# Cross attention: head dimensions permuted so that stacks, copies and shift rows move in fewer transfers, and GpSimd's list reordered

**Trace summary.** The page is one execution under the profiler, slowest core; times in us unless marked ns, Lnnn a source line. Parts: engine busy times, 40 slices in busy tenths (PEclk is TensorE's granted clock), DMA queues, the critical chain, the costliest instruction groups (busy, mean ns, idle before and its releaser), DMA issues.

```text
span 563.6 us, 17063 instructions
## 1 busy us (share of the span) xinstructions
PE 510.6 (91%) x6481; PEld 427.9 (76%) x6481; DVE 395.5 (70%) x809; ACT 322.2 (57%) x500; POOL 286.2 (51%) x212
## 2 busy tenths in 40 slices
PE   2699998789999999999999999999999885999991
PEld 1466665367888888888888888888888783899991
DVE  4867578866777877878778788778787783434552
ACT  2466575236667667576576575665766562036760
POOL 4495426564774673664745737637552016523331
PEclk9989999879999999999999999999999997799996
DMA  6009004497755746638547467385374337411103
GB/s 251 1 2 322 27 3 101 80 189 173 166 148 129 164 110 163 144 91 189 119 112 164 128 145 163 86 188 128 91 166 95 73 115 271 163 50 50 48 24 121
DMA packets 30976, 69.77 MB, mean 124 GB/s; under 512 B 15148, under 2 KB 19372, under 8 KB 30852
## 3 DMA queue, kind: packets, MB, share of 16 engines
q1 hardware_dynamic: 29752, 66.77, 47.7%
q0 software_dynamic: 1184, 2.44, 1.2%
HBM read 27.88 MB, written 7.82 MB: 63 GB/s over the span
## 4 chain that ended last, share of the span: by engine, by line
PE 66%; SPq 4%; DVE 4%; DMA 3%; ACT 2%; issue 2%; POOL 2%; ACTq 0%; POOLq 0%
PE PS L1812 14%; PE PS L1836 14%; PE PS L1852 14%; PE PS L1999 7%; PE PS L255 5%; PE PS L2013 3%; PE PS L1865 2%; PE PS L1866 2%; PE PS L1867 2%; ACT k_full L269 2%; SPq L1169 1%; PE PS L1873 1%; SPq L1176 1%; PE PS L1861 1%; DVE chunk_max L1488 1%
## 5 line engine op out<-in xcount | busy, mean ns | idle before, releaser
L1488 DVE TENSOR_REDUCE chunk_max<-PS 128x1 f32<-128x500 f32 x336 | 212.4, 672 | 56.4 <-PE PS L1812 56.3
L1376 ACT ACTIVATE P<-PS 125x896 f32<-125x896 f32 x192 | 171.3, 914 | 127.0 <-PE PS L1836 124.8
L1812 PE MATMUL PS<-k_hi,q_block_hi 128*128 128x500 f32 x336 | 131.0, 439 | 4.7 <-DVE chunk_max L1488 2.6
L278 POOL TENSOR_TENSOR k_lo<-k_full,k_hi 128x500 fp32r<-128x500 f32 x48 | 60.5, 1263 | 132.2 <-ACT k_full L269 129.3
L1836 PE MATMUL PS<-q_stack,k_stack 97*125 97x224 f32 x768 | 121.4, 282 | 1.4 <-ACT P L1376 1.2
L1836 PEld LDWEIGHTS PS<-q_stack,k_stack 97*125 97x125 f32 x768 | 109.5, 191 | 15.2 <-ACT P L1376 5.4
L1852 PE MATMUL PS<-P,values 125*32 125x112 f32 x3072 | 83.8, 261 | 0.8 <-issue 0.7
L1852 PEld LDWEIGHTS PS<-P,values 125*32 125x32 f32 x3072 | 72.0, 110 | 15.4 <-issue 9.9
L1812 PEld LDWEIGHTS PS<-k_hi,q_block_hi 128*128 128x128 f32 x336 | 61.8, 194 | 24.4 <-DVE chunk_max L1488 12.3
L255 PE MATMUL PS<-mats,ctxT 128*125 128x128 f32 x384 | 50.9, 277 | 0.0
L255 PEld LDWEIGHTS PS<-mats,ctxT 128*125 128x125 f32 x384 | 48.0, 192 | 1.3 <-issue 0.7
(11 more groups left out here) (205 smaller groups left out, 705.0 us busy)
## 6 DMA issues: line engine op xcount, KB each, us to landing
k_stack<-k_hi SPq DMA_DIRECT2D x128, 187.5 KB, 4.5
ctxT<-ctx_in SPq DMA_DIRECT2D x16, 750.0 KB, 4.3
k_stack<-k_lo SPq DMA_DIRECT2D x64, 187.5 KB, 4.5
slots<-slots_in SPq DMA_DIRECT2D x1, 4615.0 KB
experts<-wgu_in SPq DMA_DIRECT2D x8, 512.0 KB, 6.1
experts<-wd_in SPq DMA_DIRECT2D x8, 256.0 KB, 6.9
q_stack<-neg_rows SPq DMA_DIRECT2D x112, 0.5 KB, 1.7
tokens<-slots SPq DMA_DIRECT2D x21, 65.0 KB, 1.9
```

Source lines behind the costliest of these rows:

```text
L278: nc.gpsimd.tensor_tensor(k_lo[:, j, k], k_full[:, k], k_hi[:, j, k].bitcast(F32), ALU.subtract).then_inc(k_lo_ready, 1)
L1376: nc.scalar.activation(P[:, t % RING, :].rearrange("p (a n) -> p a n", a=2), PS[0:KR, 2 * (t % 2):2 * (t % 2) + 2, 0:HALF], ACT.Exp).then_ ...
L1488: nc.vector.tensor_reduce(out=chunk_max[:, n // KC, n % KC:n % KC + 1], in_=PS[:, max_bank(b, n), 0:KW], axis=AX.X, op=ALU.max).then_inc(m ...
L1812: nc.tensor.matmul(PS[:, max_bank(b, n), 0:KW], q_block_hi[:, j, 128 * t:128 * t + 128], k_hi[:, j, KW * c:KW * c + KW], start=True, stop= ...
```

**Old kernel.**

| | us |
|---|---|
| three runs | 566.9, 568.8, 569.77 (median 568.8) |
| the profiled execution's span | 563.6 |
| TensorE matmul busy | 510.6 (91%) |
| VectorE busy | 395.5 (70%) |
| ScalarE busy | 322.2 (57%) |
| GpSimd busy | 286.2 (51%) |

**Task.**

```python
q = _split_heads(query @ wq.T + bq, B)
k = _split_heads(value @ wk.T + bk, B)
v = _split_heads(value @ wv.T + bv, B)
scale = jnp.sqrt(jnp.asarray(DEPTH, dtype=q.dtype))
scores = jnp.einsum('bhqd,bhkd->bhqk', q, k) / scale
attn = jax.nn.softmax(scores, axis=-1)
ctx = jnp.einsum('bhqk,bhkd->bhqd', attn, v)
ctx = ctx.transpose(0, 2, 1, 3).reshape(B, -1, D_MODEL)
return ctx @ wo.T + bo
```

**Change tried.** The columns of wq and wk (and bq and bk) are permuted on the host, so that partition 4i + g holds row i of group g, and the head mask is permuted in the same way. A stack's 32 destination partitions then take all four groups from 128 source partitions in one transfer: a key stack takes 3 transfers where it took 12, a set of query copies 3 where it took 12 (now with the padding of each batch, 64 columns for 56), and the shift rows of one batch 2 where they took 7. The load of context 2 moves from SyncE's list in the cross attention to its list in the stage before. In GpSimd's list, context 2 is rounded before the rest of the queries is split, and its remainder is taken right after the first query stack. The remainder of the first queries moves from VectorE to GpSimd, and VectorE makes wk_lo after the first batch's maxima and no longer before them.

```diff
-    head = (row[:, None] // DH == np.arange(H)[None, :]) * 1.0
+    head = (GH * (row[:, None] % GROUPS) + row[:, None] // BLOCK == np.arange(H)[None, :]) * 1.0
...
-        STACK_DMAS = 3 * GROUPS
+        STACK_DMAS, SHIFT_DMAS = 3, 2
...
+                    sp.wait_ge(v_projected, KC)
+                    load_ctx(sp, 2, 0)
...
                         for q, part in enumerate((k_hi, k_lo, k_hi)):
-                            for g in range(GROUPS):
-                                sp.dma_start(k_stack[32 * q:32 * q + 32, j, g, :].bitcast(F32),
-                                             part[32 * g:32 * g + 32, j, :].bitcast(F32)).then_inc(stack_loaded[j], 16)
+                            sp.dma_start(k_stack[32 * q:32 * q + 32, j, :, :].bitcast(F32),
+                                         part[:, j, :].bitcast(F32).unsqueeze(1)).then_inc(stack_loaded[j], 16)
...
+                        tokens_of = slice(PITCH * batches.start, PITCH * batches.stop)
                         for q, part in enumerate((q_hi[:, :].bitcast(F32), q_hi[:, :].bitcast(F32), q_all[:, :])):
-                            for g in range(GROUPS):
-                                sp.dma_start(q_copies[32 * q:32 * q + 32, g, batches, :].bitcast(F32),
-                                             part[32 * g:32 * g + 32].rearrange("p (b n) -> p b n", n=PITCH)
-                                             [:, batches, 0:N]).then_inc(loaded, 16)
+                            sp.dma_start(q_copies[32 * q:32 * q + 32, :, batches, :].rearrange("p g b n -> p g (b n)").bitcast(F32),
+                                         part[:, tokens_of].unsqueeze(1)).then_inc(loaded, 16)
...
-                        for r, t in enumerate(range(HALF_TILES[a].start, HALF_TILES[a].stop)):
-                            sp.dma_start(q_stack[SHIFT_ROW:SHIFT_ROW + 1, j, 128 * t:128 * t + 128].bitcast(F32),
-                                         neg_rows[r:r + 1, j, a, :].bitcast(F32)).then_inc(shift_loaded[j], 16)
+                        first, last = HALF_TILES[a].start, HALF_TILES[a].stop
+                        sp.dma_start(q_stack[SHIFT_ROW:SHIFT_ROW + 1, j, 128 * first:128 * last]
+                                     .rearrange("p (r n) -> p r n", n=128).bitcast(F32),
+                                     neg_rows[0:last - first, j, a, :].unsqueeze(1).bitcast(F32)).then_inc(shift_loaded[j], 16)
...
-                    sp.wait_ge(v_projected, KC)
-                    load_ctx(sp, 2, 0)
                     sp.wait_ge(q_rest, 1)
                     load_copies(slice(2, B), copies_loaded)
...
-                    def split_context(b, j, u):
+                    def round_context(b, j, u):
...
+                    def context_rest(b, j):
+
                         pool.wait_ge(ctx_rounded, b - 1)
...
-                    pool.wait_ge(q_first, 1)
+                    own = slice(0, 2 * PITCH)
+                    pool.wait_ge(q_first_rounded, 1)
+                    nc.gpsimd.tensor_tensor(q_all[:, own], q_all[:, own], q_hi[:, own].bitcast(F32), ALU.subtract
+                                            ).then_inc(q_first, 1)
                     blocks(1, 1)
                     split_keys(pool, 1, 1, 0)
+                    round_context(2, 0, 1)
                     pool.wait_ge(q_rounded, 2)
...
                     stack_queries(0, 0)
+                    context_rest(2, 0)
                     nc.gpsimd.tensor_tensor(X[:, :, :], X[:, :, :], ROW["bo"].unsqueeze(1).broadcast_to([128, PAIRS, D]),
                                             ALU.add).then_inc(o_scaled, 1)
...
-                    split_context(2, 0, 1)
...
-                    nc.vector.tensor_tensor(q_all[:, first], q_all[:, first], q_hi[:, first].bitcast(F32), ALU.subtract
-                                            ).then_inc(q_first, 1)
...
+                    take_chunks(0, 0, range(QT7 * KC))
                     dve.wait_ge(wk_split, 1)
                     nc.vector.tensor_tensor(wk_lo[:, :], MAT["wk"], wk_hi[:, :].bitcast(F32), ALU.subtract).then_inc(wk_split, 1)
-                    take_chunks(0, 0, range(QT7 * KC))
```

More of the change, by code:

```diff
@@ L1012, in build @@
             wk_lo = sb2("wk_lo", [128, D], F32R)
-            q_copies = sb2("q_copies", [SHIFT_ROW, GROUPS, B, N], F32R)
+            q_copies = sb2("q_copies", [SHIFT_ROW, GROUPS, B, PITCH], F32R)
             q_stack = sb2("q_stack", [128, 2, HQ], F32R)
@@ L1120, in build @@
             q_first = sem("q_first")
+            q_first_rounded = sem("q_first_rounded")
             q_rest = sem("q_rest")
@@ L1273, in stack_queries @@
                             q_stack[0:SHIFT_ROW, j, :].rearrange("p (g h n) -> p g h n", g=GROUPS, h=GH),
-                            q_copies[:, :, bass.ds(b, 1), :].bitcast(F32).broadcast_to(lay), own, ALU.mult
+                            q_copies[:, :, bass.ds(b, 1), 0:N].bitcast(F32).broadcast_to(lay), own, ALU.mult
                             ).then_inc(q_stacked, 1)
-                    def split_context(b, j, u):
+                    def round_context(b, j, u):
                         pool.wait_ge(ctx_loaded[j], 16 * (u + 1))
@@ L1309, in period @@
                         if exists(b + 3, B):
-                            split_context(b + 3, 1 - j, u + 1 if j == 0 else u + 2)
+                            round_context(b + 3, 1 - j, u + 1 if j == 0 else u + 2)
+                            context_rest(b + 3, 1 - j)
                         if isinstance(b, int) and b == 0:
                             pool.wait_ge(copies_loaded, 16 * STACK_DMAS)
-                    split_context(2, 0, 1)
                     pipelined(pool, period, B)
@@ L1366, in negate_rows @@
                         if a == 0 and later(b, 2):
-                            act.wait_ge(shift_loaded[j], 16 * QT7 * u)
+                            act.wait_ge(shift_loaded[j], 16 * SHIFT_DMAS * u)
                         act.wait_ge(max_turned, 2 * b + a + 1)
@@ L1472, in _ @@
                     step.wait()
-                    step.mark(nc.vector.tensor_copy(q_hi[:, first], q_all[:, first]))
-                    step.wait()
+                    nc.vector.tensor_copy(q_hi[:, first], q_all[:, first]).then_inc(q_first_rounded, 1)
+                    dve.wait_ge(q_first_rounded, 1)
                     for a in range(2):
@@ L1828, in scores @@
                             pe.wait_ge(q_stacked, b + 1)
-                            pe.wait_ge(shift_loaded[j], 16 * QT7 * (u + 1))
+                            pe.wait_ge(shift_loaded[j], 16 * SHIFT_DMAS * (u + 1))
                         if later(b, 1) or t >= 2:
@@ L2047, in lay_out @@
     wo = wo.reshape(4, 128, D)
-    mats = [a["L0_attn_" + n] for n in MATS[:6]] + [a["L0_xattn_" + n].T for n in MATS[6:9]] + list(wo)
+    rank = np.arange(D)
+    turned = DH * (GH * (rank % GROUPS) + rank // BLOCK) + rank // GROUPS % DH
+    mats = ([a["L0_attn_" + n] for n in MATS[:6]] + [a["L0_xattn_" + n].T[:, turned] for n in MATS[6:8]]
+            + [a["L0_xattn_wv"].T] + list(wo))
     mats = np.ascontiguousarray(np.stack(mats, axis=1))
@@ L2052, in lay_out @@
     cols = np.stack([a["L0_attn_ln1_w"], a["L0_attn_ln1_b"], a["L0_attn_ln2_w"], a["L0_attn_ln2_b"],
-                     a["L0_xattn_bq"], a["L0_xattn_bk"],
+                     a["L0_xattn_bq"][turned], a["L0_xattn_bk"][turned],
                      np.repeat(a["L0_attn_tau_t"].reshape(H), DH), np.repeat(a["L0_attn_tau_c"].reshape(CH), CD)], axis=1)
```

**Effect.** Change in run time: +7.7%.

The kernel after the change took 612.67 us (median of 4; 606.82 to 614.63) against 569.25 us before, a ratio of 1.0769 with a 95% interval of 1.073 to 1.0808: 43 us slower where 564.4 us was forecast. The profiled execution's span is 612.5 us, against 563.6.

A forecast was written before the change was run, and what follows sets the result against it. After the start of cross attention TensorE alone was taken to set the pace. In the first period, 2.32 us of wait and 1.7 us of low clock sum to 4.0 us, plus 0.4 us of small waits: 564.4 us, range 562.2 to 567.0.

The forecast's parts named there:

- fewer transfers in the repeated periods should be worth nothing there: Repeated periods of cross attention, from 136 us: TensorE busy 21.69 and 21.93 of 22 us, stacks loaded a period ahead; no gain.
- The strongest other side: Merged 750 KB key stacks land slowly, first scores wait about 0.5 us, 14 times: about 571 us; chance of slower 0.04.
- The sum of 4.0 us at the first period: Start of cross attention: removing the 2.32 us wait before the key projection and 1.7 us of low clock saves 4.0 us.
- the wait of 2.32 us for the first context's remainder: TensorE stood still before the first period's key projection, at 124.28 us; requesting the context earlier, about 88 us, removes 2.32 us.
- 1.7 us of low clock behind it: After that wait, TensorE's 4.75 us of work at clock 0.64 would take about 3.0 us at full clock.
- small waits behind it: First period, after the removed wait: ScalarE and the late second key stack, 0.4 us added to the gain.
- The first scores at about 114 us should not come earlier: First period: TensorE's maximum chunks, paced by VectorE, precede the scores, so their start at about 114 us gains nothing.
- a microsecond of delay with slack: First query copies: the 0.28 us subtraction moved from VectorE to GpSimd delays them by a microsecond, which has slack.

**Why the prediction was wrong.**

The forecast was 564.4 us with a range of 562.2 to 567.0; the change took 612.67 us against 569.25.

**The step that failed: "fewer transfers in the repeated periods should be worth nothing there."** It counted a transfer by its issue (about 0.6 us on SyncE) and had, in its sum, no term for its time on the DMA engines. The main cause of the 43 us is just that time: a merged key stack, three transfers of 750 KB from 128 partitions into 32 neighbouring ones, moved at 107 to 119 GB/s where the 12 small transfers had moved mostly at 200 to 240. A stack then takes 20.2 of a period's 22 us, contexts, copies and shift rows are late behind it, and TensorE, busy for 91% of the span before, waits. Put alone into the kernel before, the merged key stacks took it from 568.98 to 638.55 us; with each stack in 12 transfers again and all else of the change kept, the kernel took 572.92 us.

**Why the rate fell.** Not for the transfers' size, number or source order: with those kept and only the destination rows changed, so that row i of part q (of a stack's three parts) goes to partition 3i + q and no longer to 32q + i, the kernel took 569.8 us and the stacks moved mostly at 180 to 240 GB/s. The packets show the fall: of those of 6,000 bytes, stacks and contexts together, a quarter took 907 ns or more, where that bound was 481 before, and a packet of a context mostly took 229 to 232 there. What the run shows is that the destination rows decide; how they do is not shown.

**The strongest other side named the cause, but its size was wrong.** It was "land so slowly that each period's first scores wait about 0.5 us", 571 us in all, with a chance of 0.04 for a slower kernel. The merged stacks did land slowly, 14.8 us (median) for a transfer of k_hi in the repeated periods. The direct wait there was 0.9 us a period (4.9 us in 130), not far from 0.5, but a repeated period grew by 1.9 us, from 22.3 to 24.2: the clock was also granted at 0.93 and no longer 1.00 in every second stretch of 26 us from 308 to 438 us. And the first periods, which this rival left out, lost 25 us: the first query copies needed 18.77 us to land behind the first key stack, the second batch's shift rows 8.67 us, and after the waits the clock was granted at 0.77 for a stretch of 27.5 us.

**The sum of 4.0 us at the first period was right in its terms, and incomplete.** It was made of the wait of 2.32 us for the first context's remainder and 1.7 us of low clock behind it. With only the order of the lists changed, both were gone (the clock was granted at 1.00 where it had been 0.64), and 4.1 us gained when the first values were weighed. The remainder was ready at 114.4 us, later than the 111 to 112 forecast and still ahead of its use at 122.2. But the time was 569.36 against 567.59 us, no gain: next behind the removed wait stood SyncE's list itself, which from 108.92 us on had 7 shift rows, 12 query copies, 12 parts of the second stack, a context and 7 more shift rows to request at about 0.6 us each and was through near 136 us, so that the second batch's scores waited until 139.07. The prediction followed one chain and put 0.4 us for "small waits behind it", without asking what ends last once that chain is shorter. About 2 us of the 4.1 were left then, and lost later. What the merging is good for is this list.

**"The first scores at about 114 us should not come earlier", and the moved subtractions.** In the kernel after they came later, at 119.72 us, for the query copies. With only the lists reordered they came 23.2 us behind the first key stack's request, as before: there the step held. Its reason, that VectorE paces the maximum chunks ahead of them, was in part misread. The row it gave for it has VectorE waiting 0.94 us for TensorE, whose seven chunks took 4.07 us at a granted clock of 0.50. The subtraction that went from VectorE to GpSimd, priced at a microsecond of delay with slack, took 0.45 us there, and with the lists alone reordered the first copies were requested 8.4 us behind the stack's first request, against 8.5 before: no delay. The subtraction for wk_lo, which the prediction did not price, took 0.28 us in the kernel after, when GpSimd was waiting; with the destination rows interleaved GpSimd was busy with operations on 896 to 1,500 columns, it took 7.78 us and TensorE waited 6.91 us. The trace of the kernel before has a second operation of this kind: a product of two tiles in SBUF, attn and gsum, took 1.22 us at 84.03 us, beside GpSimd's two operations that ran from 83.72 to 86.36, and 0.42 us at 77.31, where GpSimd was idle. Not every operation was longer beside GpSimd's work: with the subtraction ahead of the maxima it took 0.28 us inside a GpSimd operation of 1.49 us on 128 x 7 elements, and there the 36 maxima that VectorE took of scores in PSUM from 97.5 to 124.3 us lasted 0.67 to 0.68 us each, the one at 111.41 us inside GpSimd's operation of 3.36 us on 1,500 columns. What makes the difference is not shown.

**The gain was there to be had.** With rows interleaved and that subtraction before the maxima the kernel took 563.12 us against 568.98, ratio 0.9888 (0.9848 to 0.9927), a gain of 5.9 us where 4.4 were forecast. It needed both fast landing (612.67 us without it) and a short list for SyncE (569.36 without it). Whether it needed GpSimd's new order as well was not tried.

**What to carry to other kernels.**

Before merging transfers, look at the destination partitions, and read the time of a packet and not only that of an issue: here the same three transfers took the kernel to 612.67 us with 32 neighbouring rows for each, and to 569.8 us with every third row. When a wait is removed, find what comes next on the path before booking the gain. A short operation that another engine's long ones can hold up (7.78 us for 0.28) should stand where that engine is idle or has only small work.

**What the runs showed of the hardware.**

- A 6,000-byte packet of a context mostly took 229 to 232 ns in the kernel before. Over all packets of this size the median was 460 ns before, 862 with the merged stacks in 32 neighbouring rows each, and 427 with the same transfers to every third row.
- With key stacks read from every fourth partition and written to the rows of before, the median went from 460 to 689 ns. Why the source side costs here, while the merged transfer with interleaved rows has 427, stays open; it was not tried by itself.
- A VectorE operation of 0.28 us lasted 7.78 us beside GpSimd's work, through more than one operation of GpSimd, and ended at 117.75 us, just after GpSimd's fourth (115.92 + 1.69 us). Beside a GpSimd operation on 128 x 7 elements it took 0.28 us.
